# One power call per step on POOL, and row indices ahead of the first normalisation on DVE

**Profiler page.** One profiled execution on the slowest core, in us unless ns is written; L12 is line 12 of the kernel. 1 busy time (PEld: TensorE's weight loads), 2 busy tenths in 40 slices (PEclk: granted clock), 3 DMA queues, 4 the chain that ended last, 5 costly groups with the idle time before them and its releaser, 6 DMA issues.

```text
span 595.8 us, 17903 instructions
## 1 busy us (share of the span) xinstructions
PE 500.6 (84%) x4818; PEld 391.6 (66%) x4819; DVE 502.1 (84%) x1539; ACT 396.9 (67%) x938; POOL 340.0 (57%) x338
## 2 busy tenths in 40 slices
PE   1778889888888887466789999999999999888883
PEld 1556656566655655325578888888888888556662
DVE  1588888898888988868379999999999999579997
ACT  2777666777777665466366666666667676677771
POOL 5222777787878887767026666666666677700000
PEclk9998889999999999767999999999999999999998
DMA  8474666555555554623323233233323222089922
GB/s 263 156 222 148 186 185 180 181 195 181 181 181 199 195 181 137 185 94 112 98 70 89 84 89 88 84 89 87 85 84 89 89 74 68 12 295 271 291 63 72
DMA packets 86228, 83.87 MB, mean 141 GB/s; under 512 B 8412, under 2 KB 66418, under 8 KB 86194
## 3 DMA queue, kind: packets, MB, share of 16 engines
q1 hardware_dynamic: 77266, 65.78, 36.5%
q0 software_dynamic: 8928, 17.67, 8.9%
HBM read 52.73 MB, written 27.41 MB: 135 GB/s over the span
## 4 chain that ended last, share of the span: by engine, by line
PE 44%; DVE 18%; issue 12%; POOL 11%; ACT 8%; DMA 3%; SPq 1%; ACTq 1%; DVEq 0%; POOLq 0%
PE ps L1285 9%; POOL expert_rows L436 7%; PE ps L1269 6%; PE ps L1288 5%; PE ps L1271 5%; PE ps L1270 5%; PE ps L1121 5%; DVE x_all L999 3%; PE ps L1258 2%; DVE h_lo L885 2%; ACT h_hi L540 2%; DVE work L653 2%; ACT adj_sb L539 1%; DVE work L643 1%; POOL expert_out L457 1%
## 5 line engine op out<-in xcount | busy, mean ns | idle before, releaser
L457 POOL DMA_INDIRECT expert_out<-y_sb,dest x142 | 149.1, 1050 | 89.3 <-issue 60.3
L436 POOL DMA_INDIRECT expert_rows<-xr,idx x128 | 137.9, 1077 | 53.7 <-issue 35.4
L604 ACT ACTIVATE adj_sb<-ps,b 128x256 f32<-128x256 f32 x284 | 111.2, 474 | 65.4 <-PE ps L1271 59.2
L1285 PE MATMUL ps<-w,h_hi 128*128 x568 | 97.4, 273 | 1.9 <-DVE h_lo L1021 1.2
L1021 DVE TENSOR_TENSOR h_lo<-adj_sb,h_hi 128x1024 f16<-128x1024 f32 x71 | 87.5, 1233 | 2.4
L1269 PE MATMUL ps<-xb,w 128*128 128x256 f16 x284 | 77.7, 274 | 3.5 <-issue 1.1
L1288 PE MATMUL ps<-w,h_lo 128*128 x568 | 78.0, 219 | 0.0
L1270 PE MATMUL ps<-xb,w 128*128 128x256 f16 x284 | 77.4, 273 | 0.0
L1271 PE MATMUL ps<-xb,w 128*128 128x256 f16 x284 | 77.4, 273 | 0.0
L1148 PE MATMUL ps<-work 128*128 128x128 f32 x512 | 63.3, 283 | 1.7 <-issue 1.4
L1148 PEld LDWEIGHTS ps<-work 128*128 128x128 f32 x512 | 60.3, 196 | 2.8 <-issue 2.6
(11 more groups left out here) (165 smaller groups left out, 1174.6 us busy)
## 6 DMA issues: line engine op xcount, KB each, us to landing
adj_sb<-in_adj_dram SPq DMA_DIRECT2D x16, 1024.0 KB
rows_sb<-expert_rows SPq DMA_DIRECT2D x71, 130.0 KB
work<-in_x_dram SPq DMA_DIRECT2D x32, 256.0 KB
work<-expert_out SPq DMA_DIRECT2D x16, 512.0 KB, 5.0
x_all<-work SPq DMA_DIRECT2D x16, 256.0 KB, 3.5
xn_t<-xc SPq DMA_DIRECT2D x16, 256.0 KB
xcb<-xn_t SPq DMA_DIRECT2D x16, 256.0 KB, 3.3
out_dram<-x_all SPq DMA_DIRECT2D x16, 256.0 KB, 2.2
```

Of the source, the lines that this page charges most:

```text
L436: pool.indirect_dma_start(rows, bass.IndirectOffsetOnAxis(ap=idx[:, p, j:j + 1], axis=0), xr[:, p, j % T].bitcast(I32), None).then_inc(sca ...
L457: pool.indirect_dma_start(ytok, bass.IndirectOffsetOnAxis(ap=dest[:, 2 * k + h:2 * k + h + 1], axis=0), y_sb[:, k % SAVES, h], None, bound ...
L604: last = act.activation(h_sb[:, q, c, 0:BLK], ps[:, 2 * q + c // 2, (c % 2) * BLK:(c % 2 + 1) * BLK], ACT.Gelu, bias=b1[:, bass.ds(e * FC ...
L1285: pe.matmul(ps[:, 4 + q, 2 * s * D:2 * (s + 1) * D], h_hi[:, q, c, s * P:(s + 1) * P], w, start=(c == 0 and s == 0), stop=False)
```

**Starting point.**

| what | value |
|---|---|
| median time | 599.91 us |
| the profiled execution's own time | 597.87 us |
| its span | 595.8 us |
| PE busy | 500.6 us (84%) |
| DVE busy | 502.1 us (84%) |
| ACT busy | 396.9 us (67%) |
| POOL busy | 340.0 us (57%) |
| chain that ended last: scatter calls of the first stage, line 436 | 7% of the span |
| mean granted TensorE clock | 0.967 |

**Task.**

```python
x = x + gnn(layernorm(x), adj)      # x: 16 batches of 512 x 128, adj: 16 of 512 x 512
x = x + ffn(layernorm(x))           # 8 experts, each token goes to 2 of them, plus a shared one

def layernorm(x):                   # a power of -1/2 per token
    return (x - mean(x)) / sqrt(var(x) + 1e-5)

def gnn(x, adj):
    norm = power(sum(adj, -1) + 1e-6, -0.5)[..., None]      # a second power per token
    f_hom = (adj @ ((x @ theta) * norm)) * norm
    gate = sigmoid(x @ W_t + b_t)
    return elu(gate * f_hom + (1.0 - gate) * (x @ W_h))
```

**Modification.** The power of part 0 and that of part 2 are made in one call on a tile of 128 x 4 x 3, placed between the sixth and the seventh scatter. Where a step has only one of the two parts, the call covers that part's columns alone. One semaphore counts the calls, and all readers of either power wait on it. On DVE, `place` now makes `idx` first; the four tiles of the first normalisation are put between the operations that make the expert weights, and the second normalisation follows in one piece.

```diff
-            def rsqrt1(half, par):
+            def rsqrt(half, par, s0, s2):
+
                 b, turn, p = back(half, par, 0)
-                pool.wait_ge(eps1, b + 1)
-                if not (known(b) and b < 2):
-                    pool.wait_ge(mix, MIX * (b - 2) + MIX_HOM)
-                pool.tensor_tensor(rs1[:, p], pw1[:], mhalf[:], ALU.pow).then_inc(rsq1, 1)
-
-            def rsqrt2(half, par):
-                b, turn, p = back(half, par, 2)
-                pool.wait_ge(eps2, b + 1)
-                pool.tensor_tensor(rs2[:, p], pw2[:], mhalf[:, :, 0], ALU.pow).then_inc(rsq2, 1)
+                if s0:
+                    pool.wait_ge(eps1, b + 1)
+                if s2:
+                    pool.wait_ge(eps2, b - 1)
+                cols = slice(0 if s0 else 2, 3 if s2 else 2)
+                pool.tensor_tensor(rs[:, p, :, cols], pw[:, :, cols], mhalf[:, :, cols], ALU.pow).then_inc(rsq, 1)
...
                     if s4:
-                        scatter(half, par, 0, T)
-                    if s0:
-                        rsqrt1(half, par)
+                        scatter(half, par, 0, 6)
+                    if s0 or s2:
+                        rsqrt(half, par, s0, s2)
                     if s4:
-                        scatter(half, par, T, 2 * T)
-                    if s2:
-                        rsqrt2(half, par)
+                        scatter(half, par, 6, 2 * T)
...
             def normalise_tile(half, par, t):
                 b, turn, p = back(half, par, 1)
                 if t == 0:
-                    dve.wait_ge(rsq1, b + 1)
+                    dve.wait_ge(rsq, b + 1)
...
             def normalise2_tile(half, par, t):
                 b, turn, p = back(half, par, 3)
                 if t == 0:
-                    dve.wait_ge(rsq2, b + 1)
+                    dve.wait_ge(rsq, b + 3)
...
             def second_eps(half, par):
                 b, turn, p = back(half, par, 2)
                 dve.wait_ge(mix, MIX * (b + 1))
-                if not (known(b) and b == 0):
-                    dve.wait_ge(rsq2, b)
-                dve.tensor_tensor(pw2[:], mv2[:, p, :, 1], eps[:, :, 0], ALU.add).then_inc(eps2, 1)
+                dve.wait_ge(rsq, b + 2)
+                dve.tensor_tensor(pw[:, :, 2], mv2[:, p, :, 1], eps[:, :, 0], ALU.add).then_inc(eps2, 1)
...
-                if s1:
-                    normalise_tile(half, par, 0)
-                    normalise_tile(half, par, 1)
                 if s4:
                     dve.wait_ge(rank_done, b + 1)
                     dve.tensor_tensor(r_pos[:], ps[:, 7, 64:64 + T * E].rearrange("p (t e) -> p t e", e=E),
                                       reg_base[:].unsqueeze(1).to_broadcast([P, T, E]), ALU.add).then_inc(route, 1)
-                if s1:
-                    normalise_tile(half, par, 2)
-                if s4:
                     dve.wait_ge(route, r + 16)
                     dve.tensor_tensor(r_prod[:].rearrange("p (k t) e -> p k (t e)", k=2), hot2,
                                       r_pos[:].rearrange("p t e -> p (t e)").unsqueeze(1).to_broadcast([P, 2, T * E]), ALU.mult).then_inc(route, 1)
-                if s1:
-                    normalise_tile(half, par, 3)
-                if s4:
                     dve.wait_ge(route, r + 17)
                     dve.tensor_reduce(pos, r_prod[:], AX.X, ALU.add).then_inc(route, 1)
...
                     dve.tensor_copy(idx[:, p], pos).then_inc(route, 1)
+                if s1:
+                    normalise_tile(half, par, 0)
+                if s4:
                     if known(b) and b == NB - 1:
                         shared_split(0)
                     dve.wait_ge(gap_exp, b + 1)
 
                     dve.tensor_scalar(r_sum[:], r_exp[:], 1.0, WS, ALU.add, ALU.mult).then_inc(route, 1)
+                if s1:
+                    normalise_tile(half, par, 1)
+                if s4:
                     dve.wait_ge(route, r + 20)
                     dve.reciprocal(w[:, 0:T], r_sum[:]).then_inc(route, 1)
-                if s3:
-                    normalise2_tile(half, par, 0)
-                    normalise2_tile(half, par, 1)
+                if s1:
+                    normalise_tile(half, par, 2)
                 if s4:
                     dve.wait_ge(route, r + 21)
                     dve.tensor_tensor(w[:, T:2 * T], w[:, 0:T], r_exp[:], ALU.mult).then_inc(route, 1)
+                if s1:
+                    normalise_tile(half, par, 3)
                 if s3:
-                    normalise2_tile(half, par, 2)
-                    normalise2_tile(half, par, 3)
+                    for t in range(T):
+                        normalise2_tile(half, par, t)
```

More of the change, by code:

```diff
@@ L77, in build @@
         eps = sb("eps", [P, T, 2])
-        mhalf = sb("mhalf", [P, T, 2])
+        mhalf = sb("mhalf", [P, T, 3])
         iota_e = sb("iota_e", [P, T, E])
@@ L107, in build @@
         mvd = sb("mvd", [P, 2, T, 3])
-        pw1 = sb("pw1", [P, T, 2])
-        rs1 = sb("rs1", [P, 2, T, 2])
+        pw = sb("pw", [P, T, 3])
+        rs = sb("rs", [P, 2, T, 3])
         stats2 = sb("stats2", [P, T, 6])
         mv2 = sb("mv2", [P, 2, T, 2])
-        pw2 = sb("pw2", [P, T])
-        rs2 = sb("rs2", [P, 2, T])
         xr = sb("xr", [P, 2, T, RW], F16)
@@ L178, in build @@
         x2_saved, xc_saved, scattered = sem2("x2_saved"), sem2("xc_saved"), sem2("scattered")
-        stats1, eps1, rsq1, xn_done, deg_done = sem("stats1"), sem("eps1"), sem("rsq1"), sem("xn_done"), sem("deg_done")
+        stats1, eps1, rsq, xn_done, deg_done = sem("stats1"), sem("eps1"), sem("rsq"), sem("xn_done"), sem("deg_done")
         adj_turned, adj_out, xn_turned, xn_out = sem("adj_turned"), sem("adj_out"), sem("xn_turned"), sem("xn_out")
@@ L182, in build @@
             sem("proj_done"), sem("th_done"), sem("het_done"), sem("hom_done"), sem("mix"), sem("elu_min"), sem("elu_exp"))
-        eps2, rsq2, xn2_done, high_done, low_done = sem("eps2"), sem("rsq2"), sem("xn2_done"), sem("high_done"), sem("low_done")
+        eps2, xn2_done, high_done, low_done = sem("eps2"), sem("xn2_done"), sem("high_done"), sem("low_done")
         xc_turned, xc_out, logits_done, gap_exp, rank_done, route, rows_go = (
@@ L489, in messages @@
                 if tiles[0] == 0:
-                    act.wait_ge(rsq1, b + 1)
+                    act.wait_ge(rsq, b + 1)
                 if tiles[0] == 0 and not (known(b) and b < 1):
@@ L495, in messages @@
                     act.wait_ge(proj_done, T * b + t + 1)
-                    act.activation(f_sb[:, t], ps[:, 3 + t % 2, 2 * D:3 * D], ACT.Copy, scale=rs1[:, p, t, 1:2])
+                    act.activation(f_sb[:, t], ps[:, 3 + t % 2, 2 * D:3 * D], ACT.Copy, scale=rs[:, p, t, 1:2])
                     act.activation(th[:, t], ps[:, 3 + t % 2, 0:D], ACT.Tanh, scale=0.5).then_inc(th_done, 1)
@@ L639, in normalise_tile @@
                 if t == 0:
-                    dve.wait_ge(rsq1, b + 1)
+                    dve.wait_ge(rsq, b + 1)
                     if not (known(b) and b < 1):
                         dve.wait_ge(xn_turned, b)
-                last = dve.tensor_scalar(xn[:, t], xin[:, p, t], mvd[:, p, t, 0:1], rs1[:, p, t, 0:1], ALU.subtract, ALU.mult)
+                last = dve.tensor_scalar(xn[:, t], xin[:, p, t], mvd[:, p, t, 0:1], rs[:, p, t, 0:1], ALU.subtract, ALU.mult)
                 if t == T - 1:
@@ L649, in normalise2_tile @@
                 if t == 0:
-                    dve.wait_ge(rsq2, b + 1)
+                    dve.wait_ge(rsq, b + 3)
                     if not (known(b) and b < 1):
                         dve.wait_ge(high_done, b)
-                last = dve.tensor_scalar(xn2[:, t], x2[:, p, t], mv2[:, p, t, 0:1], rs2[:, p, t:t + 1], ALU.subtract, ALU.mult)
+                last = dve.tensor_scalar(xn2[:, t], x2[:, p, t], mv2[:, p, t, 0:1], rs[:, p, t, 2:3], ALU.subtract, ALU.mult)
                 if t == T - 1:
@@ L687, in first_eps @@
                 else:
-                    dve.wait_ge(rsq1, b)
-                dve.tensor_tensor(pw1[:], mvd[:, p, :, 1:3], eps[:], ALU.add).then_inc(eps1, 1)
+                    dve.wait_ge(rsq, b)
+                dve.tensor_tensor(pw[:, :, 0:2], mvd[:, p, :, 1:3], eps[:], ALU.add).then_inc(eps1, 1)
             def second_eps(half, par):
@@ L713, in combine @@
                 for t in range(T):
-                    dve.scalar_tensor_tensor(out=mix_o[:, t], in0=ps[:, 5, t * D:(t + 1) * D], scalar=rs1[:, p, t, 1:2],
+                    dve.scalar_tensor_tensor(out=mix_o[:, t], in0=ps[:, 5, t * D:(t + 1) * D], scalar=rs[:, p, t, 1:2],
                                              in1=gate[:, t], op0=ALU.mult, op1=ALU.mult).then_inc(mix, 1)
```

**Forecast.** The prediction took a loop from second variance through joint power and normalisations to bound the steady steps: 12.44 - 0.5 + 2.2 + 0.3 = 14.4 us against 14.03. At 0.4 us more in 11 to 13 steps it forecast 604 us, 597 to 609.

**Outcome.** New time over old: 1.0738, so slower.

The changed kernel takes 646.44 us, the median of 4 runs (642.46 to 653.35), against 600.14 us for the kernel before. Without the slowest run, in which the granted clock was lower (0.904 against 0.923 to 0.926), the ratio is 1.0738, with a 95% interval of 1.0695 to 1.0781. The profiled execution took 644.28 us, its span is 642.5 us (595.8 before). Mean granted TensorE clock: 0.923 (0.967 before).

A forecast was written before the change was run, and what follows sets the result against it.

The forecast's parts named there:

- the loop: First stage's steady steps: second variance, joint power, both normalisations, DVE's work to the next second variance; 14.4 us against 14.03.
- POOL's own step falls to about 12.9 us: Steady steps: with one hand-over less POOL gains about 0.8 us a step, but waits for the variance, leaving the gain unused.
- The joint call: On POOL, one 128x12 power call, about 2.2 us by the slope of 0.14 us an element, replacing 1.67 + 1.12 us.
- The index chain: On DVE, formerly hidden between tiles, it fills most of the wait for the call; normalisation starts move about 0.5 us closer.
- The other side: POOL's queue holds the 14.03 us; early indices and the shorter queue give 13.5 us steps, about 594 us; faster 0.22.

**Why the prediction was wrong, point by point.**

The forecast was 604 us, 597 to 609, slower by some 4 us. The kernel became slower by 46 us. That it would be slower was right, but the loop from which this was forecast accounts for only some 4 us of it.

- **The main cause of the measured outcome, which the prediction did not see:** the change puts two scatters behind a call that waits for the second variance, and ScalarE may overwrite the row buffer only when all eight scatters have landed. In the step from 143.00 us on, the variance is written by 142.92, the eighth scatter's rows are down at 150.20, and the overwrite starts at 150.31, 7.4 us after the variance. ScalarE stood idle for 4.10 us before it, and TensorE (3.85) and DVE (2.70) behind it. What follows leads to the next variance, so the delay comes back step after step: 17.61 us instead of 14.03, as the mean of eleven steps. With all eight scatters ahead of the call, and nothing else undone, the kernel took 603.76 us. With the call left in its place but the last two scatters reading copies, so that the overwrite need not wait for them, it took 608.81 us. With the kernel before changed only so that its own small power stood in front of the last two scatters, it took 631.51 us, against 599.54.
- **The step that failed** was the sentence that POOL's own step falls to about 12.9 us, so that it waits for the variance and its gain is not used. It treats POOL's wait as free. POOL does wait, 4.4 to 4.8 us in the steps from 126 to 160 us, but it waits with two scatters still to issue, and the prediction priced scatters only by POOL's time, never by who waits for their landing. The path from variance to call, scatters, landing and overwrite was put at nothing; in the step from 143.00 us on it held the overwrite until 150.31, 2.6 us after the second normalisation had ended (147.68). In the kernel before, the last scatter of a step started 0.8 us after the variance was written and had landed, by an estimate with the 3.32 us that the landing took after the change, some 0.4 us ahead of the overwrite. ScalarE's overwrite waited for the DMA only once there, 1.4 us, so the margin was small and hardly showed as a wait.
- **The loop of variance, joint power, normalisations and back, 14.4 us against 14.03, was right as far as it went.** With the landing wait out of the way the step measured 14.40 us with all eight scatters ahead of the call, and 14.35 with the copies. In seven of the steps with the copies, the way from the variance to the first normalisation took 2.59 to 2.80 us (put at 2.2 + 0.3), and from there to the next variance 11.60 to 11.75 (put at 12.44 - 0.5), so two small misses cancelled. It is not what bound the changed kernel.
- **The joint call**, put at 2.2 us by the slope of the two old calls, took 2.30 us. The index chain filled most of DVE's wait for the call, as expected: in the step from 143.00 us on DVE idled only 0.47 us for it.
- **The other side**, that POOL's queue holds the steps and a shorter queue frees them, did not appear: in the kernel before POOL itself paused for DVE in ten of the eleven steps, 0.5 to 2.1 us, and with all scatters ahead of the call it waited for the variance in each of the eleven, 0.9 to 2.2 us, and the step was still longer than before.
- **TensorE's clock added to the loss.** Behind the landing wait TensorE idles 2.0 to 4.8 us ahead of its transposes of the row buffer in ten of the eleven steps, where it idled at most 1.6 us before, and in every step it runs for a while at the lower of its two clocks, 1.2 GHz; the granted clock over the eleven steps was 0.86 against 0.99. The step from 126.10 to 143.00, in which the granted clock was 1.00 from 134 us on, where the chain runs through TensorE, still took 16.90 us. By that one step, an estimate, about 2.9 of the 3.58 us a step are the wait itself and 0.7 the clock, most of it in the two steps that took 20.30 and 20.12 us. No run took the clock away by itself; it was 0.98 to 1.00 again with all eight scatters ahead of the call, with seven ahead, and with the copies.

The Trainium skill, "DMA: Bandwidth & Descriptors", section "Anatomy of one DMA — SWDGE (gpsimd) path", puts the fixed cost of one DMA issued by GpSimd at about 2.0 us, most of it the confirmation that the last byte has landed before the semaphore moves. The traces agree in size for a lone scatter: with one scatter instead of two behind the call it landed 2.42 us after its start. The second of two landed 3.32 us after its own start, 0.9 us more. Whoever moves such a call behind a late event moves its landing too, and that part is not in POOL's row.

**What to carry to other kernels.**

When an engine's order is changed, ask of each instruction that moves behind a new wait who waits for its completion, not only whether its own engine has time: here it was the reuse of a buffer, in a line of ScalarE that the diff doesn't touch. A dependence that is met with a little time to spare hardly shows in the waits of the profile before (once here, 1.4 us); find it by listing the semaphores that the moved instructions raise, and every line that waits on them. An engine's slack is free for a new wait only where no other engine soon needs what is queued behind that wait.

**What the runs showed of the hardware.**

TensorE's clock fell with the new idle time. First rows of PE's timeline after, then stretches of the step from 71.83 us on (stretch, its us, busy time of PE, PEld, DVE, ACT and POOL with the instructions, granted clock, DMA share, GB/s):

```profile
81.15 1.04 PE L1101 MATMUL ps<-ident,xr 128*128 128x128 f16 x8 [4.24 <-DVE xr L654]
...
84.06 1.63 PE L1112 MATMUL ps<-w_gnn,work 128*128 128x384 f32 x2
...
90.37 0.91 PE L1112 MATMUL ps<-w_gnn,work 128*128 128x384 f32 x2
...
151.91 1.03 PE L1101 MATMUL ps<-ident,xr 128*128 128x128 f16 x8 [3.85 <-DVE xr L654]
```

```profile
78.00:80.00 2.00, 0.00 (x0) 0.00 (x0) 0.00 (x0) 0.46 (x2) 1.45 (x2) 0.97 0.76 223
80.00:82.00 2.00, 0.85 (x9) 0.85 (x10) 1.55 (x8) 1.73 (x4) 1.62 (x2) 0.50 0.17 56
...
86.00:88.00 2.00, 2.00 (x6) 0.73 (x6) 1.15 (x4) 0.59 (x3) 0.00 (x0) 0.50 0.59 125
...
90.00:92.00 2.00, 2.00 (x11) 0.94 (x10) 0.93 (x8) 1.00 (x4) 0.00 (x0) 0.97 0.66 245
```

TensorE stood idle for 4.24 us until 81.15. Towards the end of that pause the clock fell, and from 80 to 90 us the granted clock was 0.50, the lower of its two levels, 1.2 GHz. A pair of projections took 1.63 us there, and a pair of the same size 0.91 once the clock was back. This step lasted 20.30 us, the longest of the eleven. In the step from 143.00 TensorE idled 3.85 us, the clock was at 0.50 from 153 to 155 us and back at 1.00 from 155, and the step took 17.17 us, 3.1 us less after a pause of much the same length. Not every fall stands right behind such a pause: from 128 to 130 us the granted clock was 0.50 as well, with TensorE busy throughout, pauses of 0.46 and 0.36 us shortly before, and the last long one, 3.92 us, over since 117.89. What set off that fall is not shown.

The Trainium skill, "TensorE: Matmul & The Clock Gate", section "Part 1: The HAM clock gate", says that the throttled state is the default and that activity releases it. The rows of the step from 71.83 agree: 0.50 at the end of the pause, and 0.97 from 90 us on, after TensorE had worked since 81.15.
